# A gated delta-rule layer on one core: POOL's root moved into the block inverse, output projection, square section and gate moved within the slot

## The chip, the cores and the metric

The kernel runs on one core of a Trainium2 chip. The metric is the device time of that core in microseconds; the median of three runs of the kernel before is 2483.76 us (2482.94 to 2484.47). Engines are called by short names: PE (TensorE, with PEld for its weight loads), DVE (VectorE), ACT (ScalarE), POOL (GpSimd), SP (SyncE, which here only issues DMAs).

## The reference

Input x is 2 batches x 1024 tokens x 256 channels, fp32. One layer of linear attention with a delta rule, then a small linear layer; both are added to their input and layer-normalised. The attention:

```python
mixed = silu(causal_conv4(x @ Wqkv.T))                 # q, k: 16 heads of 128; v: 32 heads of 128
z, b, a = x @ Wz.T, x @ Wb.T, x @ Wa.T
beta = sigmoid(b);  g = -exp(A_log) * softplus(a + dt_bias)
q = l2norm(q) / sqrt(128);  k = l2norm(k)              # each q/k head serves two v heads
# for each token, per head:
state = state * exp(g)
delta = (v - state^T k) * beta
state = state + k delta^T
out   = state^T q
core = out * rsqrt(mean(out^2) + 1e-6) * norm_w * silu(z)
attn = core @ Wout.T
x = layernorm(x + attn);  x = layernorm(x + x @ (weight * scale).T + bias)
```

## The kernel before

**Tiling.** The token recurrence is computed in chunks of 128 tokens. For a chunk, the dependence of each token's delta on earlier ones is a unit lower-triangular 128x128 system M, and the products with the state, with M's inverse and with the decayed q-k products give the outputs and the next state. An item is one chunk of one q/k head: it has U = 4 units (2 batches x 2 value heads). There are 16 heads x 8 chunks = 128 items, and the loop's body, a slot, is run once for each; a slot works on several items at once: item t itself (m3: outputs and state), t+1 (m2: halves of the inverse), t+2 (mb: inverse of the 16x16 diagonal blocks on POOL) and t+3 (m1: projections, convolution, products of k and q). Three slots ahead of the loop fill this pipeline, with only the parts that exist by then.

**Order.** Each engine has its own body with its order written out by hand, and engines meet through semaphores (p_* set by PE, a_* by ACT, d_* by DVE, g_* by POOL). An engine takes its instructions in order, so a wait holds everything behind it. PSUM has eight banks, `bank(g)` is bank g mod 8, and many waits are there only because a bank is used again.

**PE's slot** (L321 to L483): QS, queries times state, bank 7 (L363); projections K and Q (L374, L379), Q waiting for the mp of the slot before and for `a_on`; X, the crossed products of the inverse, 64x64 tiles (L387); OT, transposes of the scaled output rows (`to_channels`, L394); KS, keys times state (L396); W, 64x64 (L400); projections V0, V1 (L407, L409); XO, 64x64 (L415); Z (L424); Y, `units(11)` (L435); N, `quarters`, 64x64 (L442); PY, `units(14)` (L447), which waits for ACT's copy ys of Y; transposes of k and q (L452); UP, the update product for the state, `units(15)` (L457); SQ, `quarters`, 64x64, the square section of the inverse (L462); KK, k times k and q (L467); VT, transposes of v (L475); WO, the output projection (`out_project`, L483), which waits for `d_o` (DVE's sum in os) and for the gate.

**ACT's slot** (L556 to L651): wo load once per head (L584, at the head of slot r = 1 in the first lap); first taps of k and q (L585); copies uf (L588); vt (L596); wx (L598); first taps of v (L599); tanh of kq (L603); a copy uf (L605); the scaled QS into os (L609); tanh of z (L613); ys (L615); three copies nn (L618 to L620); tanh of v (L624); the wh load once per head (L629); squares of k, q (L634) and of os (L640); the decays dec (L646); then, on POOL's `g_rstd`, the scaling of the output rows by the root (L650), which sets `a_on`.

**DVE's slot** (L734 to L831): vn (L770); convolution steps interleaved with si (L775) and dl (L781); the gate og (L785 calls `gate`, L834); silu of kq (L786), two steps, silu of z (L788); the sum os (L792, sets `d_o`); silu of v (L794); state (L799); the small chain tq, rec, eq, bp, wk, var (L803 to L818); kd (L821); mp (L828, sets `d_mp`); the addition of WO to acc (`add_output`, L839).

**POOL's slot** (L911 to L966): nkr and nk (L920, L923); gm (L928), which waits for `a_on`; on the arrival of `lanes` (L943) the inversion of 32 blocks of 16x16 by forward substitution, j = 1 to 14, a product (L953) and a subtraction (L957) each; the transposed copy (L961, sets `g_blk`); last the root, var to the power -1/2 (L966, sets `g_rstd`).

**SP's slot** (L233 to L281), in order: gr (L223); m_rows written from mp (L249, waits for `d_mp`); from_lanes twice (L256, waits for `g_blk`); lanes (L261, when m_rows has landed); eight loads into tu (L269, when from_lanes has landed), needed by Y; eight clears in mp (L276).

Of the kernel before, what the change touches and what calls it, by code (L numbers as in the profile page):

```python
# [10 lines left out]
P = 128  # L11
HID = 256
KT = HID // P
NB = 2
NV = 2
# [29 lines left out]
def build(nc, xwin, xtok, wall, wab, dtb, alog, normw, wout, fw, fscale, fbias, const, out):  # L45
    ctx = ExitStack()
    with ctx:
# [250 lines left out]
        def _(pe):  # L298
# [22 lines left out]
            def body(t, r, cx, loop):  # L321
# [58 lines left out]
                if do3:  # L380
# [12 lines left out]

                    to_channels(m3)  # L394

                    times_state(5, 0, p_ks)  # L396
# [62 lines left out]
                if do2:  # L459
                    pe.wait_ge(in_x, 16)  # L460
                    pe.wait_ge(a_n, m2 + 1)
                    quarters(0, 5, p_sq, (lambda u, h: nn[h, 0, u], lambda u, h: tu[h, e2, 1, u]),  # L462
                             (lambda u, h: nn[h, 1, u], lambda u, h: nn[h, 0, u]))
# [6 lines left out]

                pe.wait_ge(d_v, m1 + 1)
# [5 lines left out]

                if do3:
                    pe.wait_ge(d_o, m3 + 1)
                    if r == 1:  # L480

                        pe.wait_ge(in_wo, loop[0] * 16 + 32)
                    out_project(m3)  # L483

            def to_channels(m):

                pe.wait_ge(a_on, m + 1)
                for u in range(U):
                    last = nc.tensor.transpose(bank(8, U, P)[:, u], os_[:, u], ident)  # L489
                last.then_inc(p_ot, 1)  # L490
# [48 lines left out]
        def _(act):  # L539
# [16 lines left out]
            def body(t, r, cx, loop):  # L556
# [44 lines left out]
                act.wait_ge(d_cvk, m1 + 1)  # L601
                act.wait_ge(d_cvq, m1 + 1)
                nc.scalar.activation(kq[:, r1], ckq[:], ACT.Tanh, scale=0.5).then_inc(a_thkq, 1)  # L603
                if do3:
                    copy(uf[top, :, HB:P], by_unit(part(6, top, 1, 2)), p_xo, a_xo, m3)  # L605
                    act.wait_ge(p_ot, m3 + 1)
                    act.wait_ge(p_qs, m3 + 1)
                    for u in range(U):
                        nc.scalar.activation(os_[:, u], bank(7, U, P)[:, u], ACT.Copy,  # L609
                                             scale=si[:, r3, 2, u:u + 1]).then_inc(a_o1, 1)  # L610
                    act.wait_ge(d_og, m3 + 1)
# [4 lines left out]
                if do2:  # L616
                    act.wait_ge(p_n, m2 + 1)
                    nc.scalar.activation(nn[:, 0].rearrange("p u c -> p (u c)"), bank(5, 1, HB * U)[:, 0], ACT.Copy, scale=-1.0)  # L618
                    nc.scalar.activation(nn[top, 1].rearrange("p u c -> p (u c)"), part(0, low, 0, 1), ACT.Copy, scale=-1.0)
                    nc.scalar.activation(nn[low, 1].rearrange("p u c -> p (u c)"), part(0, top, 0, 1), ACT.Copy,  # L620
                                         scale=-1.0).then_inc(a_n, 1)
# [8 lines left out]

                act.wait_ge(p_qkt, m1 + 1)
# [32 lines left out]
        def _(dve):  # L664
# [69 lines left out]
            def body(t, r, cx, loop):  # L734
# [39 lines left out]
                conv((0, 1), (0, 2))  # L774
                nc.vector.tensor_tensor(si[:, r1], sc[:, m1], sc[:, m1], ALU.max).then_inc(d_si, 1)  # L775
                conv((0, 3), (1, 1), (1, 2))
# [6 lines left out]
                conv((2, 1), (1, 3), (3, 1), (2, 2), (3, 2))  # L783
                if do3:
                    gate(m3, (r + RING - 1) % RING)  # L785
                silu2(flat(kq[:, r1]), flat(ckq[:]), a_thkq, d_kq)  # L786
                conv((3, 3), (2, 3))
                silu2(zs[:, r1], bank(12, U, P), a_thz, d_z)  # L788
# [4 lines left out]
                wait(dve, p_vt, m1)  # L793
                silu2(flat(vch[:]), flat(cv[:]), a_thv, d_v)  # L794
                if do3:
                    dve.wait_ge(p_up, m3 + 1)
                    for u in range(U):
                        s_u = state[:, u // NV, u % NV]
                        nc.vector.scalar_tensor_tensor(s_u, s_u, si[:, r3, 4, u:u + 1], bank(15, U, P)[:, u],  # L799
                                                       ALU.mult, ALU.add).then_inc(d_s, 1)  # L800
# [5 lines left out]
                if do3:  # L806
                    nc.vector.scalar_tensor_tensor(by_batch(eq[:]), bc(tq[:, r3, NB:2 * NB], 2, NV), 4 * RMS_EPS * 4 * P,
                                                   by_batch(si[:, r3, 6, :]), ALU.mult, ALU.mult).then_inc(d_eq, 1)
# [4 lines left out]
                dve.wait_ge(d_bp, m1 + 1)  # L813
                nc.vector.tensor_tensor(wk[:], bp[:], si[:, r1, 3, :], ALU.mult).then_inc(d_wk, 1)
                if do3:
                    dve.wait_ge(d_eq, m3 + 1)
                    dve.wait_ge(a_sso, 4 * (m3 + 1))
                    nc.vector.scalar_tensor_tensor(var[:], sso[:], 4.0 / P, eq[:], ALU.mult, ALU.add).then_inc(d_var, 1)  # L818
                dve.wait_ge(d_wk, m1 + 1)
# [3 lines left out]
                    bc(by_batch(wk[:]), 3, P), ALU.mult).then_inc(d_kd, 1)  # L823

# [6 lines left out]
                if do3:  # L831
                    add_output(m3, loop[1] * RING + r)
# [75 lines left out]
        def _(pool):  # L908
            steps = 2 + 2 * (BLK - 2)

            def body(t, r, cx, loop):  # L911
# [18 lines left out]
                if steady or mb >= 0:  # L930
# [18 lines left out]
                    for j in range(1, BLK - 1):  # L949
                        n = BLK - 1 - j  # L950
                        part = prod[:, 0:n * j].rearrange("p (i c) -> p i c", i=n)
# [10 lines left out]


                if steady:
                    pool.wait_ge(d_var, m3 + 1)
                    nc.gpsimd.tensor_tensor(rstd[:], var[:], mhalf[:], ALU.pow).then_inc(g_rstd, 1)  # L966
# [80 lines left out]
```

## Time and profile before

| | |
|---|---|
| median of three runs | 2483.76 us |
| the profiled execution | 2484.12 us, span 2482.2 us |
| PE / PEld busy | 2381.9 us (96%) / 1949.9 us (79%) |
| DVE busy | 2065.0 us (83%) |
| ACT busy | 1831.5 us (74%) |
| POOL busy | 1698.9 us (68%) |
| mean granted clock of PE | 0.992 |
| chain that ended last | PE 74%, POOL 8%, ACT 6%, DMA 4% |

Busy time counts only instructions that do work; PE's are pipelined, so 96% doesn't say that PE is at its peak. A timeline row says when a group of instructions starts (us from the span's start), how long it lasts, and in brackets how long the engine was idle before it and what ended that.

### The profile page before, as it was taken

How to read it: one execution, taken by the hardware profiler on the slowest of the kernel's cores; microseconds unless marked ns; L12 is line 12 of the kernel's file. 1: busy time of each engine (PE TensorE's matmuls, PEld its weight loads, DVE VectorE, ACT ScalarE, POOL GpSimd, SP SyncE). 2: the span in 40 equal slices, each digit the busy share in tenths (PEclk: the TensorE clock that was granted, in tenths of full speed). 3: DMA queues.
4: the chain of work that ended last, by engine and by line, in shares of the span. 5: the costliest groups of instructions: out<-in, count | busy, mean ns of one | idle time of the engine just before them, and what ended most of it. 6: DMA issues, size and time to landing. Idle time of an engine off the chain costs nothing.

```text
span 2482.2 us, 79972 instructions
## 1 busy us (share of the span) xinstructions
PE 2381.9 (96%) x23918; PEld 1949.9 (79%) x23918; DVE 2065.0 (83%) x5470; ACT 1831.5 (74%) x6234; POOL 1698.9 (68%) x4565
## 2 busy tenths in 40 slices
PE   4799999999999999999999999999999999999996
PEld 3678787887878888788887888888888888888885
DVE  3788888888888888888888888888888888888888
ACT  1577777777777777777777777777777777777772
POOL 0677677776767767677677776767767777677774
PEclk9899999999999999999999999999999999999998
DMA  3212222212222221221222122121212222221121
GB/s 132 45 38 56 42 52 45 49 40 45 52 45 49 48 50 40 45 49 46 52 44 54 36 47 51 44 54 40 57 37 44 54 41 56 41 52 41 40 57 36
DMA packets 406620, 120.91 MB, mean 49 GB/s; under 512 B 307064, under 2 KB 384712, under 8 KB 406344
## 3 DMA queue, kind: packets, MB, share of 16 engines
q1 hardware_dynamic: 401992, 103.76, 19.1%
q10 hardware_dynamic: 4608, 16.91, 2.3%
q8 instruction: 9, 0.15, 0.0%
q14 instruction: 11, 0.09, 0.0%
HBM read 71.35 MB, written 44.90 MB: 47 GB/s over the span
## 4 chain that ended last, share of the span: by engine, by line
PE 74%; POOL 8%; ACT 6%; DMA 4%; issue 3%; DVE 3%; POOLq 1%; SPq 0%; ACTq 0%; DVEq 0%
PE bank L338 16%; PE bank L332 13%; PE bank L424 9%; PE bank L344 7%; PE bank L497 7%; PE bank L467 4%; POOL prod L953 3%; PE bank L357 3%; POOL tl L957 3%; PE bank L401 3%; PE bank L416 3%; PE bank L489 3%; PE bank L389 3%; DMA m_rows<-mp 2%; ACT ys L572 2%
## 5 line engine op out<-in xcount | busy, mean ns | idle before, releaser
L957 POOL TENSOR_TENSOR tl<-tl,prod 32x14 f32<-32x14 f32 (+6 forms) x1820 | 554.6, 305 | 142.6
L953 POOL TENSOR_TENSOR prod<-lanes,tl 32x14 f32<-32x14 f32 (+6 forms) x1820 | 474.9, 261 | 142.5
L338 PE MATMUL bank<-xw,wh 128*128 (+1 forms) x2096 | 529.8, 394 | 21.2 <-ACT os L650 15.4
L338 PEld LDWEIGHTS bank<-xw,wh 128*128 128x128 f32 x2096 | 380.3, 190 | 104.4 <-issue 37.4
L753 DVE SCALAR_TENSOR_TENSOR cv<-bank,wh,cv 128x256 f32<-128x256 f32 x786 | 343.7, 480 | 136.1 <-ACT cv L567 134.9
L753 DVE SCALAR_TENSOR_TENSOR ckq<-bank,wh,ckq 128x256 f32<-128x256 f32 x786 | 367.6, 481 | 24.6 <-ACT ckq L567 11.7
L943 POOL TENSOR_TENSOR tl<-lanes,cst 32x256 f32<-32x256 f32 x130 | 109.0, 839 | 302.4 <-DMA lanes<-m_rows 302.4
L650 ACT ACTIVATE os<-os,rstd 128x128 f32<-128x128 f32 x512 | 163.6, 390 | 175.6 <-POOL rstd L966 175.6
L424 PE MATMUL bank<-xw,wh 128*128 (+1 forms) x1048 | 262.4, 392 | 16.4 <-DVE ckq L753 7.1
L344 PE MATMUL bank<-state,kq 128*128 128x256 f32 x1024 | 263.5, 380 | 0.0
L497 PE MATMUL bank<-wo,og 128*128 128x256 f32 x1032 | 245.7, 381 | 0.9 <-DVE og L837 0.9
L928 POOL TENSOR_TENSOR gm<-gr,cst 128x512 f32<-128x512 f32 x131 | 166.3, 1270 | 113.8 <-ACT os L650 59.6
L828 DVE SCALAR_TENSOR_TENSOR mp<-bank,bp,dec 128x256 f32<-128x256 f32 x524 | 217.3, 478 | 23.4 <-ACT dec L646 21.4
L424 PEld LDWEIGHTS bank<-xw,wh 128*128 128x128 f32 x1048 | 187.8, 189 | 56.7 <-issue 26.2
L567 ACT ACTIVATE ckq<-bank,wh 128x256 f32<-128x256 f32 x262 | 123.7, 472 | 128.2 <-PE bank L338 128.2
L792 DVE TENSOR_TENSOR os<-os,bank 128x512 f32<-128x512 f32 x128 | 88.0, 687 | 150.6 <-PE bank L332 150.6
L572 ACT ACTIVATE uf<-bank 64x256 f32<-64x256 f32 x512 | 191.5, 374 | 28.2 <-PE bank L390 22.0
L497 PEld LDWEIGHTS bank<-wo,og 128*128 128x128 f32 x1032 | 187.1, 191 | 21.5 <-issue 1.1
L344 PEld LDWEIGHTS bank<-state,kq 128*128 128x128 f32 x1024 | 184.9, 191 | 19.9
L567 ACT ACTIVATE cv<-bank,wh 128x256 f32<-128x256 f32 x262 | 123.9, 474 | 101.4 <-PE bank L338 101.4
L646 ACT ACTIVATE dec<-gm,si 128x128 f32<-128x128 f32 x524 | 167.2, 401 | 0.0
L332 PEld LDWEIGHTS bank<-dl,uf 128*128 128x128 f32 x1024 | 123.9, 191 | 42.2 <-issue 37.2
(135 smaller groups left out, 5607.7 us busy)
## 6 DMA issues: line engine op xcount, KB each, us to landing
gr<-g_rows SPq DMA_DIRECT2D x132, 256.0 KB, 3.3
m_rows<-mp SPq DMA_DIRECT2D x130, 256.0 KB, 2.3
mp<-cst SPq DMA_DIRECT2D x1040, 4.0 KB, 1.8
tu<-from_lanes SPq DMA_DIRECT2D x1032, 8.0 KB, 1.7
wh<-wall ACTq DMA_DIRECT2D x16, 776.0 KB, 4.4
from_lanes<-tl SPq DMA_DIRECT2D x258, 32.0 KB
lanes<-m_rows SPq DMA_DIRECT2D x130, 32.0 KB, 1.9
wo<-wout ACTq DMA_DIRECT2D x16, 256.0 KB, 3.0
```

The source lines that it names most:

```text
L332: last = nc.tensor.matmul(bank(g, U, P)[:, u], left(u), right(u), start=True, stop=True)
L338: last = nc.tensor.matmul(bank(g, NB, WIN), w[:, n, k, :], xw[:, cx, k, :, :], start=k == 0, stop=k == KT - 1)
L344: last = nc.tensor.matmul(bank(g, NB, 2 * P)[:, b], kq[:, r3, b, n, :], state[:, b].rearrange("p v d -> p (v d)"), start=True, stop=True)
L424: last = nc.tensor.matmul(zb[:, v], w[:, 4 + v, k, :], xw[:, cx, k, :, TAPS - 1:WIN], start=k == 0, stop=k == KT - 1)
L497: last = nc.tensor.matmul(bank(22, NB, HID)[:, b], og[:, NV * b + v], wo[:, v, :], start=v == 0, stop=v == NV - 1)
L567: nc.scalar.activation(dst, bank(g, NB, WIN)[:, :, 0:P], ACT.Copy, scale=taps[:, TAPS * n:TAPS * n + 1]).then_inc(a_tap, 1)
L572: nc.scalar.activation(dst, src, ACT.Copy, scale=scale).then_inc(done, 1)
L646: nc.scalar.activation(dec[:, u], gm[:, u], ACT.Exp, bias=si[:, r1, 0, u:u + 1]).then_inc(a_dec, 1)
L753: nc.vector.scalar_tensor_tensor(dst, bank(g, NB, WIN)[:, :, i:i + P], taps[:, TAPS * n + i:TAPS * n + i + 1], dst, ALU.mult, ALU.add).the ...
L828: nc.vector.scalar_tensor_tensor(mp[:, r1, u], bank(20, 4, P)[:, 2 * (u // NV):2 * (u // NV) + 2], bp[:, u:u + 1], bc(dec[:, u], 1, 2), AL ...
L953: nc.gpsimd.tensor_tensor(part, bc(lanes[:, j, j + 1:], 2, j), bc(tl[:, 0, j, 0:j], 1, n), ALU.mult).then_inc(g_step, 1)
L957: nc.gpsimd.tensor_tensor(tl[:, 0, j + 1:, 0:j], tl[:, 0, j + 1:, 0:j], part, ALU.subtract).then_inc(g_step, 1)
```

## The change

Instructions change their place on four engines; nothing is added or removed. SP's part is unchanged.

- PE: keys times state before the transposes of the output rows; the output projection behind the update product; behind it KK, then the square section SQ, then VT at the slot's end.
- ACT: the scaled QS into os and the copy uf come before the tanh of kq; the tanh of v (and the wh load) before the three copies nn.
- DVE: the convolution steps in another order; the gate directly behind dl (value scaling); eq earlier; silu of kq behind silu of z; silu of v before the sum os; var before wk; the addition to acc before mp.
- POOL: the root stands inside the inversion, ahead of step j = 13, and waits for `d_var` there. After it come the two last steps and the transposed copy.

```diff
@@ PE
+                    times_state(5, 0, p_ks)
+
                     to_channels(m3)
-
-                    times_state(5, 0, p_ks)
...
                     units(15, p_up, lambda u: kd[:, r3, u], lambda u: ys[:, u])
 
+                if do3:
+                    pe.wait_ge(d_o, m3 + 1)
+                    if r == 1:
+
+                        pe.wait_ge(in_wo, loop[0] * 16 + 32)
+                    out_project(m3)
+
+                pe.wait_ge(d_z, m1 + 1)
+                for b in range(NB):
+                    last = nc.tensor.matmul(bank(20, NB, 2 * P)[:, b], kq[:, r1, b, 0, :],
+                                            kq[:, r1, b].rearrange("p n i -> p (n i)"), start=True, stop=True)
+                last.then_inc(p_kk, 1)
+
                 if do2:
                     pe.wait_ge(in_x, 16)
                     pe.wait_ge(a_n, m2 + 1)
                     quarters(0, 5, p_sq, (lambda u, h: nn[h, 0, u], lambda u, h: tu[h, e2, 1, u]),
                              (lambda u, h: nn[h, 1, u], lambda u, h: nn[h, 0, u]))
-
-                pe.wait_ge(d_z, m1 + 1)
...
                 last.then_inc(p_vt, 1)
-
-                if do3:
-                    pe.wait_ge(d_o, m3 + 1)
...
-                    out_project(m3)
@@ ACT
-                act.wait_ge(d_cvk, m1 + 1)
-                act.wait_ge(d_cvq, m1 + 1)
-                nc.scalar.activation(kq[:, r1], ckq[:], ACT.Tanh, scale=0.5).then_inc(a_thkq, 1)
-                if do3:
-                    copy(uf[top, :, HB:P], by_unit(part(6, top, 1, 2)), p_xo, a_xo, m3)
+                if do3:
                     act.wait_ge(p_ot, m3 + 1)
                     act.wait_ge(p_qs, m3 + 1)
                     for u in range(U):
                         nc.scalar.activation(os_[:, u], bank(7, U, P)[:, u], ACT.Copy,
                                              scale=si[:, r3, 2, u:u + 1]).then_inc(a_o1, 1)
+                    copy(uf[top, :, HB:P], by_unit(part(6, top, 1, 2)), p_xo, a_xo, m3)
+                act.wait_ge(d_cvk, m1 + 1)
+                act.wait_ge(d_cvq, m1 + 1)
+                nc.scalar.activation(kq[:, r1], ckq[:], ACT.Tanh, scale=0.5).then_inc(a_thkq, 1)
...
                     copy(ys[:], bank(11, U, P), p_y, a_y, m3, -1.0)
+                act.wait_ge(d_cv0, m1 + 1)
+                act.wait_ge(d_cv1, m1 + 1)
+                nc.scalar.activation(vch[:], cv[:], ACT.Tanh, scale=0.5).then_inc(a_thv, 1)
...
                 if do2:
                     act.wait_ge(p_n, m2 + 1)
@@ DVE
-                conv((0, 1), (0, 2))
+                conv((0, 1), (0, 2), (1, 1))
                 nc.vector.tensor_tensor(si[:, r1], sc[:, m1], sc[:, m1], ALU.max).then_inc(d_si, 1)
-                conv((0, 3), (1, 1), (1, 2))
+                conv((1, 2), (0, 3), (1, 3))
...
                                                        vt[:, r3, u], ALU.mult, ALU.subtract).then_inc(d_dl, 1)
-                conv((2, 1), (1, 3), (3, 1), (2, 2), (3, 2))
-                if do3:
                     gate(m3, (r + RING - 1) % RING)
+                conv((2, 1), (3, 1), (2, 2))
+                if do3:
+                    nc.vector.scalar_tensor_tensor(by_batch(eq[:]), bc(tq[:, r3, NB:2 * NB], 2, NV), 4 * RMS_EPS * 4 * P,
+                                                   by_batch(si[:, r3, 6, :]), ALU.mult, ALU.mult).then_inc(d_eq, 1)
+                conv((2, 3), (3, 2), (3, 3))
+                silu2(zs[:, r1], bank(12, U, P), a_thz, d_z)
                 silu2(flat(kq[:, r1]), flat(ckq[:]), a_thkq, d_kq)
-                conv((3, 3), (2, 3))
-                silu2(zs[:, r1], bank(12, U, P), a_thz, d_z)
+                wait(dve, p_vt, m1)
+                silu2(flat(vch[:]), flat(cv[:]), a_thv, d_v)
                 if do3:
                     dve.wait_ge(p_py, m3 + 1)
                     dve.wait_ge(a_o1, 4 * (m3 + 1))
                     nc.vector.tensor_tensor(os_[:], os_[:], bank(14, U, P), ALU.add).then_inc(d_o, 1)
-                wait(dve, p_vt, m1)
-                silu2(flat(vch[:]), flat(cv[:]), a_thv, d_v)
-                if do3:
                     dve.wait_ge(p_up, m3 + 1)
...
                     nc.vector.scalar_tensor_tensor(var[:], sso[:], 4.0 / P, eq[:], ALU.mult, ALU.add).then_inc(d_var, 1)
+                dve.wait_ge(d_bp, m1 + 1)
+                nc.vector.tensor_tensor(wk[:], bp[:], si[:, r1, 3, :], ALU.mult).then_inc(d_wk, 1)
...
                     bc(by_batch(wk[:]), 3, P), ALU.mult).then_inc(d_kd, 1)
+                if do3:
+                    add_output(m3, loop[1] * RING + r)
@@ POOL
                         n = BLK - 1 - j
+                        if steady and j == BLK - 3:
+                            pool.wait_ge(d_var, m3 + 1)
+                            nc.gpsimd.tensor_tensor(rstd[:], var[:], mhalf[:], ALU.pow).then_inc(g_rstd, 1)
...
-                if steady:
-                    pool.wait_ge(d_var, m3 + 1)
-                    nc.gpsimd.tensor_tensor(rstd[:], var[:], mhalf[:], ALU.pow).then_inc(g_rstd, 1)
```

## Rows read from the trace of the kernel before

**Rows 1.** totals of waits: engine, line <- what it waited for: us, times, longest

```profile
PE bank L338 <- ACT os L650: 15.4, 17, 1.3
```

**Rows 2.** timeline of ACT in an ordinary slot

```profile
1213.13 1.28 ACT L650 ACTIVATE os<-os,rstd 128x128 f32<-128x128 f32 x4 [1.33 <-POOL rstd L966]
1224.10 0.60 ACT L572 ACTIVATE ys<-bank 128x512 f32<-128x512 f32 x1 [0.42 <-PE bank L332]
```

**Rows 3.** timeline of ACT, first and last tanh of z in 128 slots

```profile
108.84 0.60 ACT L613 ACTIVATE zs<-bank 128x512 f32<-128x512 f32 x1 [0.23 <-PE bank L424]
...
2426.41 0.60 ACT L613 ACTIVATE zs<-bank 128x512 f32<-128x512 f32 x1 [0.23 <-PE bank L424]
```

**Rows 4.** timeline of PE and its weight loads, two slots that follow each other

```profile
1194.76 1.03 PE L344 MATMUL bank<-state,kq 128*128 128x256 f32 x4
...
1212.81 1.03 PE L344 MATMUL bank<-state,kq 128*128 128x256 f32 x4
1214.52 0.74 PEld L338 LDWEIGHTS bank<-xw,wh 128*128 128x128 f32 x4 [0.21 <-issue]
...
1222.91 0.97 PEld L332 LDWEIGHTS bank<-dl,uf 128*128 128x128 f32 x8 [0.32 <-issue]
1226.08 0.97 PEld L332 LDWEIGHTS bank<-ys,kd 128*128 128x128 f32 x8
...
1227.80 1.13 PE L467 MATMUL bank<-kq 128*128 128x256 f32 x4
1229.20 1.89 PE L497 MATMUL bank<-wo,og 128*128 128x256 f32 x8
1230.93 1.03 PE L344 MATMUL bank<-state,kq 128*128 128x256 f32 x4
```

**Rows 5.** timeline of PE, the query projection in a long slot

```profile
1160.26 1.12 PE L338 MATMUL bank<-xw,wh 128*128 x4 [0.85 <-ACT os L650]
```

**Rows 6.** timeline of ACT's DMA queue, the slot before the long one

```profile
1139.93 0.35 ACTq L584 DMA_DIRECT2D wo<-wout  x1
```

**Rows 7.** chain of waits through the same stretch: start, us, what

```profile
1140.18 3.37 DMA m_rows<-mp
```

**Rows 8.** page, DMA issues: KB each, median us to landing

```profile
m_rows<-mp SPq DMA_DIRECT2D x130, 256.0 KB, 2.3
tu<-from_lanes SPq DMA_DIRECT2D x1032, 8.0 KB, 1.7
```

**Rows 9.** timeline of POOL in an ordinary slot

```profile
1218.01 0.84 POOL L943 TENSOR_TENSOR tl<-lanes,cst 32x256 f32<-32x256 f32 x1 [2.19 <-DMA lanes<-m_rows]
...
1228.22 0.22 POOL L953 TENSOR_TENSOR prod<-lanes,tl 32x26 f32<-32x26 f32 x1
...
1230.20 1.01 POOL L966 TENSOR_TENSOR rstd<-var,mhalf 128x4 f32<-128x4 f32 x1
```

**Rows 10.** timeline of DVE in the same slot

```profile
1225.95 0.69 DVE L792 TENSOR_TENSOR os<-os,bank 128x512 f32<-128x512 f32 x1 [1.18 <-PE bank L332]
1226.68 0.69 DVE L760 SCALAR_TENSOR_TENSOR vch<-vch,cv 128x512 f32<-128x512 f32 x1
...
1229.01 0.16 DVE L818 SCALAR_TENSOR_TENSOR var<-sso,eq 128x4 f32<-128x4 f32 x1
...
1230.04 1.66 DVE L828 SCALAR_TENSOR_TENSOR mp<-bank,bp,dec 128x256 f32<-128x256 f32 x4 [0.22 <-ACT dec L646]
```

**Rows 11.** timeline of SP's DMA queue in the same slot

```profile
1213.60 0.40 SPq L249 DMA_DIRECT2D m_rows<-mp  x1
1216.94 3.64 SPq L269 DMA_DIRECT2D tu<-from_lanes  x8
```

**Rows 12.** timeline of ACT in the first filling slot

```profile
62.55 0.63 ACT L624 ACTIVATE vch<-cv 128x512 f32<-128x512 f32 x1
```

**Rows 13.** POOL's subtractions in the inversion: duration ns min/median/max

```profile
L957 POOL TENSOR_TENSOR tl<-tl,prod x1820: 206/267/871, 73.8 to 2432.4; 32x14 f32<-32x14 f32 x26, 32x44 f32<-32x44 f32 x26, 32x56 f32<-32x56 f32 x26, 32x36 f32<-32x36 f32 x26
```

**Rows 14.** timeline of PE in the first filling slot

```profile
62.57 0.66 PE L452 MATMUL bank<-cst,kq 128*128 128x128 f32 x4 [0.67 <-DVE cv L753]
```

More of the change, by code:

```diff
@@ L463, in body @@
                              (lambda u, h: nn[h, 1, u], lambda u, h: nn[h, 0, u]))
-                pe.wait_ge(d_z, m1 + 1)
-                for b in range(NB):
-                    last = nc.tensor.matmul(bank(20, NB, 2 * P)[:, b], kq[:, r1, b, 0, :],
-                                            kq[:, r1, b].rearrange("p n i -> p (n i)"), start=True, stop=True)
-                last.then_inc(p_kk, 1)
                 pe.wait_ge(d_v, m1 + 1)
@@ L476, in body @@
                 last.then_inc(p_vt, 1)
-                if do3:
-                    pe.wait_ge(d_o, m3 + 1)
-                    if r == 1:
-                        pe.wait_ge(in_wo, loop[0] * 16 + 32)
-                    out_project(m3)
             def to_channels(m):
@@ L615, in body @@
                     copy(ys[:], bank(11, U, P), p_y, a_y, m3, -1.0)
+                act.wait_ge(d_cv0, m1 + 1)
+                act.wait_ge(d_cv1, m1 + 1)
+                nc.scalar.activation(vch[:], cv[:], ACT.Tanh, scale=0.5).then_inc(a_thv, 1)
+                if steady and r == 0:
+                    with act.If(loop[1] > 0):
+                        act.dma_start(wh[:], wall[loop[0] + 1]).then_inc(in_w, 16)
                 if do2:
@@ L621, in body @@
                                          scale=-1.0).then_inc(a_n, 1)
-                act.wait_ge(d_cv0, m1 + 1)
-                act.wait_ge(d_cv1, m1 + 1)
-                nc.scalar.activation(vch[:], cv[:], ACT.Tanh, scale=0.5).then_inc(a_thv, 1)
-                if steady and r == 0:
-                    with act.If(loop[1] > 0):
-                        act.dma_start(wh[:], wall[loop[0] + 1]).then_inc(in_w, 16)
                 act.wait_ge(p_qkt, m1 + 1)
@@ L782, in body @@
                                                        vt[:, r3, u], ALU.mult, ALU.subtract).then_inc(d_dl, 1)
-                conv((2, 1), (1, 3), (3, 1), (2, 2), (3, 2))
+                    gate(m3, (r + RING - 1) % RING)
+                conv((2, 1), (3, 1), (2, 2))
                 if do3:
-                    gate(m3, (r + RING - 1) % RING)
+                    nc.vector.scalar_tensor_tensor(by_batch(eq[:]), bc(tq[:, r3, NB:2 * NB], 2, NV), 4 * RMS_EPS * 4 * P,
+                                                   by_batch(si[:, r3, 6, :]), ALU.mult, ALU.mult).then_inc(d_eq, 1)
+                conv((2, 3), (3, 2), (3, 3))
+                silu2(zs[:, r1], bank(12, U, P), a_thz, d_z)
                 silu2(flat(kq[:, r1]), flat(ckq[:]), a_thkq, d_kq)
-                conv((3, 3), (2, 3))
-                silu2(zs[:, r1], bank(12, U, P), a_thz, d_z)
+                wait(dve, p_vt, m1)
+                silu2(flat(vch[:]), flat(cv[:]), a_thv, d_v)
                 if do3:
@@ L805, in body @@
                 nc.vector.reciprocal(rec[:], tq[:, r1]).then_inc(d_rec, 1)
-                if do3:
-                    nc.vector.scalar_tensor_tensor(by_batch(eq[:]), bc(tq[:, r3, NB:2 * NB], 2, NV), 4 * RMS_EPS * 4 * P,
-                                                   by_batch(si[:, r3, 6, :]), ALU.mult, ALU.mult).then_inc(d_eq, 1)
                 dve.wait_ge(d_rec, m1 + 1)
@@ L812, in body @@
                                                ALU.mult, ALU.mult).then_inc(d_bp, 1)
-                dve.wait_ge(d_bp, m1 + 1)
-                nc.vector.tensor_tensor(wk[:], bp[:], si[:, r1, 3, :], ALU.mult).then_inc(d_wk, 1)
                 if do3:
@@ L830, in body @@
                         bc(dec[:, u], 1, 2), ALU.mult, ALU.mult).then_inc(d_mp, 1)
-                if do3:
-                    add_output(m3, loop[1] * RING + r)
             def gate(m, ring):
```

## The prediction, made before the changed kernel was run

> **What bounds the kernel now.** I read the totals of waits first, then one ordinary slot engine by engine, then a slot that is longer. Times inside a slot are counted from the start of PE's query-times-state product (QS), t = 0 at 1212.81.
>
> The totals of waits show PE idle for ACT's scaled output rows 15.4 us in all, 17 times [rows 1], though ACT itself idles 1.33 us before them in an ordinary slot, for POOL's root [rows 2]. So the late root is mostly hidden, and PE, which has no larger wait inside the loop, is what bounds an ordinary slot. The rows of z's tanh [rows 3] give the loop's pace: 127 slots in 2317.57 us, 18.249 each. PE's starts [rows 4] show two kinds of ordinary slot, 18.05 (1194.76 to 1212.81) and 18.12 (1212.81 to 1230.93). In the second kind the weights of the query projection (Q) are loaded at 1214.52, 0.21 after the loads of K end, because the scaled rows came only at 1214.41 [rows 2, 4].
>
> In the long slot Q starts at 1160.26 after 0.85 us of idleness, released by ACT's scaled rows [rows 5]. Its origin is a slot back: ACT's load of wo went out at 1139.93 [rows 6], 0.25 us before SP wrote m_rows at 1140.18, and that write took 3.37 us to land [rows 7] against a median of 2.3 [rows 8]. The lanes load waits for it, so POOL's inversion, and the root behind it, came 1.1 us late. This happens once per head, sixteen times. If every slot took 18.05, the loop would be shorter by 2317.57 - 127 x 18.05 = **25.2 us**. That is the whole prize.
>
> **POOL's root inside the inverse.** Now j = 13 starts at t = 15.41 (1228.22) and the root at 17.39, ending at 18.40 [rows 9]. Var starts at 16.20 [rows 10], and moved ahead of wk it ends at about 16.3. POOL reaches j = 13 at 15.7 (0.3 late, see below), waits 0.6 us there, and does the root from 16.3 to 17.3: 1.1 us earlier than now. The scaled rows follow by 1.1 us, to t = 0.5 of the next slot, where Q wants them at 1.5. The bubble of the 18.12 slots goes. In a long slot POOL reaches j = 13 at about 16.8; root to 17.8, rows at 1.0: still in time, so that stall goes too. The price: what is left of the inversion (17.39 - 15.41 = 1.98) now ends at 19.3 instead of 17.4. It has slack: SP sends from_lanes behind m_rows, whose issue alone takes 0.40 [rows 11], and that will be at about 19.7. Then nkr, nk and gm run about 0.9 later, all before the next lanes, for which POOL idled 2.19 us [rows 9].
>
> **Accumulation ahead of mp.** Now mp runs 17.23 to 18.89, and behind it comes the addition to acc, of the size of os's (0.69) [rows 10]. With the addition first, mp starts at about 17.5 (0.2 us of idleness before mp is filled) and ends at 19.2, **0.3 later**. KK, now behind the output projection, ends at 17.1, early enough. Waiting for mp are: Q of the next slot, at t = 1.5 against 1.15, not delayed; SP's m_rows, and behind it in SP's queue from_lanes, lanes, the eight tu loads and the eight clears: all 0.3 later. The last tu load goes out at 1220.58 and takes 1.7 to land; PE loads weights for the state product Y at 1222.91 [rows 4, 8, 11]. Slack 0.63, of which 0.3 is used. vn follows mp directly without the addition between, so it is 0.2 to 0.3 earlier.
>
> **Output projection behind the update product.** PE's own sum: the same products. WO lasts 1.73 (1229.20 to 1230.93) and KK about 1.0 wherever they stand. The changes between 64x64 tiles and the full array number ten per slot before and after; only their neighbours change. I bound this at -0.05 to +0.05 us per slot (KK, after a tiled group, lasts a little over QS, 1.13 against 1.03 for four 256-column products each, and half of that is the most that its new place may give or another's take [rows 4]) and take 0: +-6 us for the range. The new need: the sum in os must be there when the update product (UP) has loaded its weights, t = 14.24 [rows 4]. ACT ends ys at 11.89 [rows 2]; the v tanh (0.63 [rows 12]) now follows directly, to 12.58; DVE's v silu (0.69) 12.62 to 13.31; os (0.69), overlapping it by some 0.08 as successive rows do, ends at 13.92 [rows 10]. PE loaded weights 0.11 after ACT's rows [rows 2, 4], so WO could load at 14.03: **slack 0.2**. This is the tightest place of the change.
>
> What can eat it is POOL. The subtractions of its inversion (L957) have a median of 0.267 us and a longest of 0.871 [rows 13]; the difference, 0.60, is near a silu's 0.69. And v's silu starts at 1226.68, behind os's end at 1226.64, where other neighbours on DVE overlap by some 0.08 [rows 10]. Both read as one engine waiting for the other. The Trainium skill, page SBUF — State Buffer, section "Who interferes with whom", says a DVE instruction with two SBUF inputs and a GpSimd instruction that reads SBUF exclude each other for whole instructions. By that rule, the trace agrees: 0.60 us. From the rows alone v's silu may wait up to one POOL operation, 0.27, which would put os at 14.2 and WO 0.1 late.
>
> **Square section at the end.** SQ now ends near 17.7, its copies nn being ready at 13.7 (three copies behind v tanh, 0.6 later than now). vn needs it only at 19.2. Free.
>
> **Gate behind value scaling, conv order, silu order.** All on DVE, same instructions. The gate comes at about 6.4 instead of 9.2; its transpose comes 0.9 later than now, at 4.9: free. Silu of kq now ends at about 12.3, and its transposes are due on PE at 12.9: free by 0.5, hidden by the state product. eq (0.15) moves into idle time.
>
> **Before and behind the loop.** In the three filling slots nothing hides kq's silu: now the transposes start at 62.57 [rows 14]. The tanh of z is done at 62.55, where the next one starts [rows 12]; two silus of 0.69 end at 63.9: +1.3 us. It recurs in the second slot and partly in the third, where POOL's chain decides: bounds +1.3 and +3.9, taken +2.0. The last root behind the loop is 1.1 earlier, and nothing hides it: -1.1.
>
> **Sum.** The profiled execution took 2484.12 (span 2482.2), 0.36 over the median of 2483.76. 2484.12 - 25.2 + 2.0 - 1.1 = 2459.8, said as **2460**.
>
> **Rivals.**
> *B, the output projection waits a little.* v silu meets a POOL operation each slot, WO is 0.1 late: 127 x 0.1 = 12.7, so 2472.5. For it: three engines' phases meet within 0.1 us and repeat in every slot. Against: the silu of kq before it makes POOL stand, so POOL restarts in step with DVE.
> *C, the blocks come late.* POOL's inversion ends 1.9 us later. If it overshoots SP's turn by over 0.33, Y waits for tu. At 0.2 us per slot: +25, all the gain, 2485. Against: 0.4 us between 19.3 and 19.7, and 0.33 more.
> *D, slower.* The root (1.01 us) now starts on POOL the moment var is done, and DVE's next instruction is wk, with two SBUF inputs. If POOL gets there first, wk stands until 17.3, as the long subtractions stand for silus; kd, acc and mp end 1.0 later, at t = 2.15 of the next slot, and Q, due at 1.5, loses 0.65 plus the 0.1 of the signal: 127 x 0.75 = +95, 2555. It decides at wk starting later than about 0.05 behind var's end. Against: wk starts 0.08 after var *starts*, as neighbours do. The Trainium skill's page SBUF — State Buffer, same section, gives the lock to whoever issues first; by it too this hangs on the order alone.
> *E, the change doesn't remove the long slots.* The wo load then still delays m_rows, and something else of that chain, such as the tu loads, is late in its place. 16 slots keep their 1.05 us: 2460 + 17 = 2477. Against: wo goes out with the rows, now 1.1 us earlier, while m_rows is 0.3 later, so they should hardly meet.
>
> **Chances.** A 0.56; B 0.20; C 0.09; D 0.07; E 0.08. A measurement of this kernel can tell about 0.2% (5 us) from no change. Faster by more: A, B and half of E with some of its spread, 0.81. Within: half of C, the rest of E, 0.09. Slower: D and the bad end of C, 0.10. Range: A with its +-6 and the filling slots' bounds reaches down to 2453; upward B and most of E are taken in, to 2479; C and D are left out.
>
> **What would show it.** Right: every interval of z's tanh at 18.05, none over 18.3; no wait of Q for the scaled rows; POOL idle about 0.6 before the root; SP's m_rows 0.3 later in the slot; ordinary wo slots. Step by step: WO's weights with no idleness ahead of them (B otherwise); Y with none for tu (C); wk within 0.1 of var (D); m_rows' landing the same in the wo slot (E). The forecast is wrong if PE's interval stays at 18.12 or over without such a wait: then the order of products itself costs.

## The result, and the profile after

The changed kernel takes 2422.4 us (median of four runs, 2420.95 to 2422.88) against 2483.35 of the kernel before on the same chip: ratio 0.9753, interval 0.9736 to 0.9770. The forecast was 2460, the range 2453 to 2479: the sign was right, the size wrong by more than half of the gain. It gained 61 us where I had worked out a largest prize of 25.2 for the loop.

The head of the page after, span and PE's busy time:

```profile
span 2420.5 us, 79972 instructions
PE 2342.5 (97%) x23918; PEld 1960.2 (81%) x23918; DVE 2071.6 (86%) x5470; ACT 1806.6 (75%) x6234; POOL 1707.3 (71%) x4565
```

The first and the last tanh of z, as in [rows 3]:

```profile
109.75 0.60 ACT L614 ACTIVATE zs<-bank 128x512 f32<-128x512 f32 x1 [0.32 <-PE bank L424]
...
2366.41 0.60 ACT L614 ACTIVATE zs<-bank 128x512 f32<-128x512 f32 x1 [0.31 <-PE bank L424]
```

127 slots in 2256.66 us, 17.769 each against 18.249: the loop got 60.9 us shorter, so the whole gain is in it. An ordinary slot is 17.72 us, 0.33 below the 18.05 that I had taken for PE's own work.

Where do 0.33 us go? The chain of waits through PE's part of a slot is read group against group. Before (start, us, what; L489 is OT, L344 QS or KS, L424 Z, L332 the products Y, PY and UP, L357 SQ, L467 KK, L475 VT):

```profile
1216.29 0.59 PE bank L489 x4
1216.88 0.86 PE bank L344 x4
...
1220.92 0.07 issue
1221.00 1.99 PE bank L424 x8
1222.99 1.09 PE bank L332 x8
...
1227.24 0.62 PE bank L357 x32
1227.87 1.06 PE bank L467 x4
1228.93 0.44 PE bank L475 x4
```

After (L468 is KK, L482 VT; Z stands first, and of the three groups of L332 the first is Y, the second PY, the third UP; of the two of L344 the first is QS, the second KS):

```profile
1209.73 1.92 PE bank L424 x8
...
1211.66 0.91 PE bank L332 x8
...
1213.23 1.16 PE bank L332 x8
...
1214.83 0.89 PE bank L332 x8
1215.72 1.73 PE bank L497 x8
1217.45 0.86 PE bank L468 x4
1218.32 0.62 PE bank L357 x32
1218.94 0.59 PE bank L482 x4
1219.53 0.87 PE bank L344 x4
...
1222.78 1.06 PE bank L344 x4
1223.84 0.44 PE bank L489 x4
```

Four groups only exchange a surcharge: the first full-array group behind a 64x64 group lasts longer. KK falls from 1.06 to 0.86 and VT rises from 0.44 to 0.59; OT falls from 0.59 to 0.44 and KS rises from 0.87 (0.86 in the slot shown) to 1.06. Sum: -0.20 + 0.15 - 0.15 + 0.19 = -0.01. The gain is in two groups that the change moves nowhere on PE: **Z**, 1.99 and 0.07 of issue ahead of it, now 1.92 (-0.14), and **Y**, 1.09, now 0.91 (-0.18). Together with the -0.01 that is -0.33.

What these two waited for stands in DVE's timeline before. The last tap of q and the gate:

```profile
1220.38 0.48 DVE L753 SCALAR_TENSOR_TENSOR ckq<-bank,wh,ckq 128x256 f32<-128x256 f32 x1
1222.05 0.74 DVE L837 SCALAR_TENSOR_TENSOR og<-bank,nw,zs 128x512 f32<-128x512 f32 x1
```

and PE's weight loads for Z in the same slot; those for Y, at 1222.91, are in [rows 4]:

```profile
1220.99 1.59 PEld L424 LDWEIGHTS bank<-xw,wh 128*128 128x128 f32 x8 [0.20 <-issue]
```

The tap ends at 1220.86 and Z's weights load at 1220.99. The gate ends at 1222.79 and Y's load at 1222.91. All the slots of the trace give the same: Y's weights start 0.11 to 0.13 us behind the gate's end 127 times of 129, Z's 0.12 to 0.14 behind the tap's 127 times of 133 (the rest are at the two ends of the run). The profile books this idleness of PEld as "issue", with 0.32 and 0.20 us; groups 64x64 show such figures too (0.34 ahead of XO) with nothing late. In the changed kernel the last group of q's and k's taps and the gate end at 1206.80 and 1208.49,

```profile
1205.53 1.27 DVE L754 SCALAR_TENSOR_TENSOR ckq<-bank,wh,ckq 128x256 f32<-128x256 f32 x3
1207.75 0.74 DVE L836 SCALAR_TENSOR_TENSOR og<-bank,nw,zs 128x512 f32<-128x512 f32 x1
```

and the weights of Z and Y load without any idleness, 2.8 to 2.9 us after them:

```profile
1209.66 1.59 PEld L424 LDWEIGHTS bank<-xw,wh 128*128 128x128 f32 x8
1211.28 1.07 PEld L332 LDWEIGHTS bank<-dl,uf 128*128 128x128 f32 x8
```

The root went nearly as forecast. DVE's var and wk, then POOL's root:

```profile
1217.34 0.15 DVE L815 SCALAR_TENSOR_TENSOR var<-sso,eq 128x4 f32<-128x4 f32 x1
1217.45 0.16 DVE L817 TENSOR_TENSOR wk<-bp,si 128x4 f32<-128x4 f32 x1
```

```profile
1217.57 1.02 POOL L952 TENSOR_TENSOR rstd<-var,mhalf 128x4 f32<-128x4 f32 x1 [0.17 <-DVE var L815]
```

wk starts before var ends (1217.49), and the root 0.08 behind var's end, after 0.17 us of idleness. That idleness is 0.17 in 97 of 128 slots and 0.59 in 24; the forecast had 0.6 for every slot. The scaled rows are in time for Q in each slot. In the slot with the wo load (ACT's queue, then SP's, then POOL's lanes in the same slot)

```profile
1112.53 0.35 ACTq L584 DMA_DIRECT2D wo<-wout  x1
```

```profile
1114.20 0.40 SPq L249 DMA_DIRECT2D m_rows<-mp  x1
```

```profile
1118.62 0.85 POOL L942 TENSOR_TENSOR tl<-lanes,cst 32x256 f32<-32x256 f32 x1 [2.12 <-DMA lanes<-m_rows]
```

wo goes out 1.67 us ahead of m_rows where it was 0.25 [rows 6, 7], and POOL's idleness before the lanes is the usual 2.1. ACT waits with this load for the output projection (`p_wo`), which PE now does earlier in the slot. What is left once per head is a slot of 18.04, with idleness of 0.29 ahead of QS, called "issue", where the head's loop turns:

```profile
1095.19 0.73 PEld L344 LDWEIGHTS bank<-state,kq 128*128 128x128 f32 x4 [0.29 <-issue]
```

### The profile page after: what moved, and what is told of

The parts are those of the page before. It is cut to its first block, busy times and chain, and to the rows that moved or that the text cites. A ratio compares the mean times of both kernels' runs of the same rounds, so it can differ in the third digit from the quotient of the medians.

```text
span 2420.5 us, 79972 instructions
## 1 busy us (share of the span) xinstructions
PE 2342.5 (97%) x23918; PEld 1960.2 (81%) x23918; DVE 2071.6 (86%) x5470; ACT 1806.6 (75%) x6234; POOL 1707.3 (71%) x4565
## 4 chain that ended last, share of the span: by engine, by line
PE 91%; ACT 4%; DVE 2%; issue 1%; DMA 1%; POOL 1%; SPq 0%; POOLq 0%; DVEq 0%; ACTq 0%
PE bank L338 20%; PE bank L332 16%; PE bank L344 10%; PE bank L424 10%; PE bank L497 9%; PE bank L468 5%; PE bank L357 3%; ACT ys L572 3%; PE bank L401 3%; PE bank L416 3%; PE bank L482 3%; PE bank L389 3%; PE bank L452 2%; PE bank L489 2%; PE bank L305 1%
## 5 line engine op out<-in xcount | busy, mean ns | idle before, releaser
L959 POOL TENSOR_TENSOR tl<-tl,prod 32x14 f32<-32x14 f32 (+6 forms) x1820 | 530.1, 291 | 142.6
L955 POOL TENSOR_TENSOR prod<-lanes,tl 32x14 f32<-32x14 f32 (+6 forms) x1820 | 508.2, 279 | 132.5
L338 PEld LDWEIGHTS bank<-xw,wh 128*128 128x128 f32 x2096 | 388.8, 191 | 77.5 <-DVE mp L829 5.4
L754 DVE SCALAR_TENSOR_TENSOR cv<-bank,wh,cv 128x256 f32<-128x256 f32 x786 | 356.0, 481 | 94.4 <-ACT cv L567 89.6
L754 DVE SCALAR_TENSOR_TENSOR ckq<-bank,wh,ckq 128x256 f32<-128x256 f32 x786 | 344.4, 479 | 32.8 <-ACT ckq L567 17.0
L344 PE MATMUL bank<-state,kq 128*128 128x256 f32 x1024 | 278.1, 394 | 0.9
L424 PE MATMUL bank<-xw,wh 128*128 (+1 forms) x1048 | 260.9, 390 | 0.0
L497 PE MATMUL bank<-wo,og 128*128 128x256 f32 x1032 | 244.2, 379 | 0.9 <-DVE og L836 0.9
L829 DVE SCALAR_TENSOR_TENSOR mp<-bank,bp,dec 128x256 f32<-128x256 f32 x524 | 216.6, 476 | 0.0
L801 DVE SCALAR_TENSOR_TENSOR state<-state,si,bank 128x128 f32<-128x128 f32 x512 | 143.6, 342 | 82.3 <-PE bank L332 82.3
L424 PEld LDWEIGHTS bank<-xw,wh 128*128 128x128 f32 x1048 | 187.0, 188 | 30.7
L497 PEld LDWEIGHTS bank<-wo,og 128*128 128x128 f32 x1032 | 186.2, 190 | 21.1 <-issue 1.1
L344 PEld LDWEIGHTS bank<-state,kq 128*128 128x128 f32 x1024 | 174.2, 190 | 26.3 <-issue 4.4
L332 PE MATMUL bank<-ys,mp 128*128 128x128 f32 x1024 | 148.3, 288 | 8.0
```

What stands on the lines that cost most here:

```text
L332: last = nc.tensor.matmul(bank(g, U, P)[:, u], left(u), right(u), start=True, stop=True)
L338: last = nc.tensor.matmul(bank(g, NB, WIN), w[:, n, k, :], xw[:, cx, k, :, :], start=k == 0, stop=k == KT - 1)
L344: last = nc.tensor.matmul(bank(g, NB, 2 * P)[:, b], kq[:, r3, b, n, :], state[:, b].rearrange("p v d -> p (v d)"), start=True, stop=True)
L424: last = nc.tensor.matmul(zb[:, v], w[:, 4 + v, k, :], xw[:, cx, k, :, TAPS - 1:WIN], start=k == 0, stop=k == KT - 1)
L497: last = nc.tensor.matmul(bank(22, NB, HID)[:, b], og[:, NV * b + v], wo[:, v, :], start=v == 0, stop=v == NV - 1)
L754: nc.vector.scalar_tensor_tensor(dst, bank(g, NB, WIN)[:, :, i:i + P], taps[:, TAPS * n + i:TAPS * n + i + 1], dst, ALU.mult, ALU.add).the ...
```

## The experiments

All times are medians, and each ratio is taken against runs of the kernel before on the same chip. Those took 2483.6 us beside the root alone, the gate alone, q's tap alone and the three together; 2480.3 beside PE's order back, the late gate, the root back and the further step; 2483.9 beside the other four. The changed kernel's 2422.4 stands against 2483.35, so a run beside 2480.3 stands some 3 us higher against it by the ratios than by the medians. The theory: PE had three late signals in a slot (semaphores set only after PE could have gone on), the scaled rows (root), the gate ahead of Y, and q's last tap ahead of Z, and the change removes all three. The rival: the new order of PE's products is what is cheaper.

### Each of the three alone, and the three together

The root alone, in POOL's block inverse of the kernel before, ahead of the product of j = 13; its own lines at the slot's end go:

```diff
                         n = BLK - 1 - j
+                        if steady and j == BLK - 3:
+                            pool.wait_ge(d_var, m3 + 1)
+                            nc.gpsimd.tensor_tensor(rstd[:], var[:], mhalf[:], ALU.pow).then_inc(g_rstd, 1)
...
-                if steady:
-                    pool.wait_ge(d_var, m3 + 1)
-                    nc.gpsimd.tensor_tensor(rstd[:], var[:], mhalf[:], ALU.pow).then_inc(g_rstd, 1)
```

> Kernel before, POOL's root alone moved into the inversion ahead of j = 13. Theory 1 (PE waited for three signals: the scaled rows, the gate ahead of Y, the last tap of q ahead of Z; each part of the change removes one): only the waits for the scaled rows go, slots of 18.05 and one a head some 0.3 to 0.4 longer, about 2463 us. Theory 2 (the new order of PE's products is what made each slot 0.33 shorter): the same 2463. Theory 3 (the root alone did it all): about 2422.

Measured 2458.9 us (ratio 0.9898, 0.9882 to 0.9915). Slots of 18.04 to 18.06, 124 of them, with no long ones left but three of 18.3 to 18.7: -25 us, the 25.2 that the prediction had for this part. The wo load still meets m_rows here, 0.48 us ahead of it: POOL starts on the lanes a median of 5.33 us behind m_rows' issue in the sixteen wo slots, 4.42 in the others. The inversion is still 0.9 late there; the earlier root has room for it.

The gate alone, behind the four dl:

```diff
                                                        vt[:, r3, u], ALU.mult, ALU.subtract).then_inc(d_dl, 1)
-                conv((2, 1), (1, 3), (3, 1), (2, 2), (3, 2))
-                if do3:
                     gate(m3, (r + RING - 1) % RING)
+                conv((2, 1), (1, 3), (3, 1), (2, 2), (3, 2))
```

> Kernel before, the gate alone moved directly behind dl on DVE. Theory 1: Y's weights no longer load 0.12 us behind the gate's end, 0.18 us a slot less on PE, but the root's chain (mp's end to the scaled rows, 18.94 us, and from Q's weights to mp's end, 17.18 us: a loop over two slots) then binds at about 18.02 a slot and eats half: 2470 to 2477 us. Without that loop it would be 2483 - 127 x 0.18 = 2460. Theory 2: no change, 2483.

Measured 2473.6 (0.9957, 0.9940 to 0.9974), inside the expected 2470 to 2477. Its pace shows the loop over two slots. The tanh of z, five slots in a row:

```profile
1182.19 0.60 ACT L613 ACTIVATE zs<-bank 128x512 f32<-128x512 f32 x1 [0.22 <-PE bank L424]
1200.37 0.60 ACT L613 ACTIVATE zs<-bank 128x512 f32<-128x512 f32 x1 [0.23 <-PE bank L424]
1218.22 0.60 ACT L613 ACTIVATE zs<-bank 128x512 f32<-128x512 f32 x1 [0.23 <-PE bank L424]
1236.47 0.60 ACT L613 ACTIVATE zs<-bank 128x512 f32<-128x512 f32 x1 [0.22 <-PE bank L424]
1254.33 0.60 ACT L613 ACTIVATE zs<-bank 128x512 f32<-128x512 f32 x1 [0.23 <-PE bank L424]
```

18.18, 17.85, 18.25, 17.86: in the short slot PE is free of the gate, and the next one waits for the scaled rows. These hang on a loop over two slots: Q, then KK and mp, SP's m_rows and lanes, POOL's inversion and root, ACT's scaled rows, and Q again two slots on. The 109 slots without the long ones are 18.04 in the mean, against 18.02 by the sum of that loop.

Only q's last tap, (1, 3), ahead of dl:

```diff
-                conv((0, 3), (1, 1), (1, 2))
+                conv((0, 3), (1, 1), (1, 2), (1, 3))
...
-                conv((2, 1), (1, 3), (3, 1), (2, 2), (3, 2))
+                conv((2, 1), (3, 1), (2, 2), (3, 2))
```

> Kernel before, only the last tap of q on DVE ahead of dl. Theory 1: Z's weights no longer load 0.13 us behind that tap, 0.14 us a slot less on PE, about half of it eaten by the root's loop over two slots: 2472 to 2479 us. Theory 2: no change, 2483.

Measured 2484.0 (1.0000, 0.9990 to 1.0009): nothing, outside what theory 1 expected. The gate, and the weights of Z and Y behind it:

```profile
1204.62 0.74 DVE L837 SCALAR_TENSOR_TENSOR og<-bank,nw,zs 128x512 f32<-128x512 f32 x1
```

```profile
1203.42 1.59 PEld L424 LDWEIGHTS bank<-xw,wh 128*128 128x128 f32 x8
1205.47 0.63 PEld L332 LDWEIGHTS bank<-dl,uf 128*128 128x128 f32 x5 [0.46 <-issue]
```

Z's weights load without a wait now; Y's idleness grew from 0.32 to 0.46, and they still load 0.11 behind the gate's end (1205.36). The two waits lie one behind the other: taking away the first only lengthens the second. The expectation had missed this.

The three edits together, in the kernel before, and nothing else:

> Kernel before with the three together: root inside the inversion, gate behind dl, last tap of q ahead of dl; PE's order, ACT's order, the silus and the place of the addition stay as before. Theory 1: all of the gain, slots of 17.72, 2420 to 2430 us. Theory 2: 2463, since PE's order is the old one.

Measured 2417.0 (0.9729, 0.9713 to 0.9745), the slot 17.72. This decides between the two theories: PE's and ACT's old orders stand unchanged in it. All the other moves of the change together bring nothing beyond it; the whole change is 5 us slower (2422.4), and the two intervals of the ratio just overlap. The single effects are -24.6, -10.0 and +0.4, in sum -34; together they give -66.5.

The edits of the gate and of q's tap together, without the root's:

> Kernel before with the gate behind dl and the last tap of q ahead of dl, the root at its old place. The tap alone gave nothing, since Y behind Z then still waited for the gate, at an unchanged time. If that is so, with the gate out of the way the tap is worth something: by the root's loop over two slots (18.94 + 0.11 + 17.18 - 0.32) / 2 = 17.96 us a slot and the long slots on top, 2462 to 2470 us, below the gate's 2473.6. If the tap is worth nothing at all: 2473.6 again.

Measured 2463.0 (0.9917, 0.9901 to 0.9934), as expected: behind the gate's removal the tap is worth 10.6 us, with the root still at its old place. Most slots are of two kinds, 17.72 to 17.81 and 18.05 to 18.12; the 109 without the long ones are 17.92 in the mean, near the 17.96 of the loop, and 18 long ones last 18.7 to 19.4.

### The changed kernel with one part taken back

PE's whole body as in the kernel before (KS behind OT; SQ ahead of KK; the output projection last), with ACT, DVE and POOL as in the changed one. The last of the three moves:

```diff
-                if do3:
-                    pe.wait_ge(d_o, m3 + 1)
...
-                    out_project(m3)
...
                 last.then_inc(p_vt, 1)
+                if do3:
+                    pe.wait_ge(d_o, m3 + 1)
...
+                    out_project(m3)
```

> Changed kernel with PE's order of before (transposes of the rows ahead of keys times state; SQ behind UP, then KK, VT, and the output projection last); ACT, DVE and POOL as in the changed kernel. Theory 1: the products cost the same in either order, 2418 to 2430 us. Theory 2 (the order is worth 0.33 us a slot): about 2464.

Measured 2572.7 (1.0372, 1.0355 to 1.0390), 150 us above the changed kernel (154 by the ratios); neither theory had that. DVE's addition to acc (L842) and mp (L829):

```profile
1197.62 0.69 DVE L842 TENSOR_TENSOR acc<-acc,bank 128x512 f32 x1 [1.39 <-PE bank L497]
1198.23 1.65 DVE L829 SCALAR_TENSOR_TENSOR mp<-bank,bp,dec 128x256 f32<-128x256 f32 x4
```

PE's output projection, and Q of the next slot:

```profile
1195.57 1.89 PE L497 MATMUL bank<-wo,og 128*128 128x256 f32 x8
1199.94 1.15 PE L338 MATMUL bank<-xw,wh 128*128 x4 [0.73 <-DVE mp L829]
```

The addition, ahead of mp, waits 1.39 us for the projection that is last on PE again; mp ends at 1199.88, and Q idles 0.73 for it; the slots are 18.94 in the mean, 1.17 more than in the changed kernel. So I took back the addition too, behind mp:

```diff
-                if do3:
-                    add_output(m3, loop[1] * RING + r)
                 dve.wait_ge(p_kk, m1 + 1)
...
                         bc(dec[:, u], 1, 2), ALU.mult, ALU.mult).then_inc(d_mp, 1)
+                if do3:
+                    add_output(m3, loop[1] * RING + r)
```

> The run with PE's order of before (2572.7 us), and besides it the addition to acc on DVE behind mp again. Theory 1 (the loss there was the addition: ahead of mp it waits for the output projection, which stood last, and Q of the next slot waits for mp): the loss goes altogether and PE's order is worth nothing by itself, 2412 to 2426 us. Theory 2 (PE's order itself costs, by the full-array and tiled products next to each other): it stays above 2500.

Measured 2418.5 (0.9737, 0.9721 to 0.9754): the loss is gone whole. PE's old order comes out 4 us below the changed kernel; the two intervals overlap.

The same diff alone, with PE's new order kept:

> Changed kernel with the addition to acc behind mp again. mp and all DMAs behind it 0.3 us earlier, vn 0.3 later; by the theory neither is on PE's path: 2418 to 2424 us, no change. The other way: vn late for X, 2425 to 2435.

Measured 2421.2 (0.9747, 0.9731 to 0.9763): the addition ahead of mp is worth nothing here. This run and the one before it differ in PE's order alone and ran on one chip: 2421.2 (2420.9 to 2421.9) with the new order, 2418.5 (2417.0 to 2419.1) with the old one. Ordinary slots are 17.72 or 17.73 in both, and only the new order has the slots of 18.03 to 18.11 where the head's loop turns. The two moves belong together, though: the addition may stand ahead of mp only while the projection is not the last thing on PE. Ahead of KK it need not be; in the further step below it stands behind KK, and nothing is lost.

The gate of the changed kernel late again, from its place behind dl:

```diff
-                    gate(m3, (r + RING - 1) % RING)
...
-                conv((2, 3), (3, 2), (3, 3))
+                conv((2, 3))
+                if do3:
+                    gate(m3, (r + RING - 1) % RING)
+                conv((3, 2), (3, 3))
```

> Changed kernel with the gate on DVE behind the third tap of the first v tile instead of behind dl, so that it ends about 0.3 us later in the slot than the time at which Y's weights load now. Theory 1: Y's weights load 0.12 behind the gate's end in every slot and Y ends about 0.38 later: 2422 + 127 x 0.38 = 2470 us (2455 to 2485). Theory 2: no change, 2422.

Measured 2480.1 (0.9997, 0.9988 to 1.0007): 58 us for a gate that is late again (61 by the ratios), 0.46 a slot (18.18 against 17.72). The expectation had 0.38. DVE's gate and PE's weights:

```profile
1202.05 0.73 DVE L838 SCALAR_TENSOR_TENSOR og<-bank,nw,zs 128x512 f32<-128x512 f32 x1
```

```profile
1202.90 0.97 PEld L332 LDWEIGHTS bank<-dl,uf 128*128 128x128 f32 x8 [0.63 <-issue]
```

0.12 us behind the gate's end, as before. A late gate can thus be made at will, and every slot pays for it.

The root of the changed kernel back at the end of POOL's slot, the reverse of the first diff:

> Changed kernel with POOL's root back behind the inversion. Theory 1 with the root's loop over two slots: (18.94 + 0.11 + 17.18 - 0.32 + 0.3) / 2 = 18.1 us a slot, and the long slots are back: 2465 to 2482 us, so that the root's place is worth 40 to 60 here against 20 in the kernel before. If the parts simply add: 2422 + 20 = 2442.

Measured 2477.7 (0.9988, 0.9978 to 0.9997): the root's place is worth 55 us in the changed kernel (58 by the ratios) and 25 in the kernel before, as the loop over two slots says: 110 slots are 18.07 in the mean, against the 18.1 of the sum, and 17 long ones are back.

### A further step

With these three signals gone, PE's chain still has ACT's ys between Y and PY (0.61 us and 0.06 around it, of which N covers 0.62), and PY, 1.16, lasts 0.27 more than UP. k's and q's transposes can stand there.

With them go KK, ahead of the output projection, and DVE's silu of kq, ahead of that of z:

```diff
-                if do3:
-                    pe.wait_ge(a_y, m3 + 1)
-                    units(14, p_py, lambda u: mp[:, r3, u, 1, :], lambda u: ys[:, u])
...
                 last.then_inc(p_qkt, 1)
                 if do3:
+                    pe.wait_ge(a_y, m3 + 1)
+                    units(14, p_py, lambda u: mp[:, r3, u, 1, :], lambda u: ys[:, u])
...
-                silu2(zs[:, r1], bank(12, U, P), a_thz, d_z)
                 silu2(flat(kq[:, r1]), flat(ckq[:]), a_thkq, d_kq)
+                silu2(zs[:, r1], bank(12, U, P), a_thz, d_z)
```

> Changed kernel with k's and q's transposes on PE between N and PY, the silu of kq ahead of z's silu on DVE, and KK ahead of the output projection. PE now stands 0.2 us before PY's weights for ACT's ys; the transposes (0.44) would fill that: PY 1.16 to 0.89, 0.2 to 0.27 us a slot less: 2388 to 2400 us. Against it: os is ready later against PE, so the output projection may wait, and kq's silu may not be ready for the transposes: 2415 to 2440 then.

Measured 2400.0 (0.9675, 0.9659 to 0.9691), **the fastest of all**, some 20 us below the changed kernel (22 by the medians, 19 by the ratios). Its chain of waits (L332 Y; L357 N; L448 transposes; L332 x16 PY and UP; L461 KK; L497 WO):

```profile
1201.53 0.89 PE bank L332 x8
1202.42 0.62 PE bank L357 x32
1203.04 0.59 PE bank L448 x4
1203.63 1.79 PE bank L332 x16
1205.41 0.87 PE bank L461 x4
1206.28 1.73 PE bank L497 x8
```

The copy ys is no longer in it. PY with UP is 1.79 (1.16 + 0.89 before), while the transposes took over the surcharge behind N, 0.59 for 0.44.

The first part of this diff alone, the transposes between N and PY, in the kernel with the three edits:

> The kernel with the three moves alone (2417.0 us), and k's and q's transposes on PE between N and PY. In the changed kernel the same step took the slot from 17.72 to 17.55: 2417 - 127 x 0.17 = 2395 us (2390 to 2400). If the sum in os now holds the slot's end back, which PE's order of before hides, nothing shows; if the silu of kq is late for the transposes, 2400 to 2417.

Measured 2408.7 (0.9697, 0.9681 to 0.9713): 8 us of the expected 22. Its slots are 17.65, not 17.55. On its chain of waits X takes 0.11 more (0.04 of issue, then 0.27 for its first pair of products against 0.20 in the kernel of 2400.0). X may start late there because vn stands behind the addition, which in this kernel still follows mp. This reading was not tried by itself. If it holds, it is the one use found for the addition ahead of mp.

## Why the prediction was wrong, point by point

- **What failed is the step on the gate behind value scaling**, which was called free and so stood in the sum as nothing, and with it the sentence on the 25.2 us, "That is the whole prize". I asked when the gate could start, not who waits for it. PE's Y has `pe.wait_ge(d_og)` in its list of six waits, since N behind it writes the bank that the gate reads. The gate ended at t = 9.98 and Y's weights loaded at 10.10: I had the second number in [rows 4] and read its idleness of 0.32 as ordinary issue. The gate's move alone gave 10 us, and taking it back in the changed kernel cost 58.
- **The same for the order of the convolution steps**, in the same step of the prediction. Z waits for q's last tap. Alone that is worth nothing, behind the gate 10.6 us.
- **The floor of 18.05 was no floor.** The slot that I took for PE's own work held 0.32 us of such waits. 127 x 0.33 = 42 us are the part of the gain that was not in the sum.
- **The root was right in mechanism and size**: 25.2 forecast, 24.6 measured alone. Rival E didn't come, but the argument against it was wrong. The wo load does not go out well ahead of m_rows because of the earlier root: with the root alone it is 0.48 us ahead, and the inversion is 0.9 late. It is 1.67 ahead in the changed kernel through the earlier output projection, which the prediction didn't name. The long slots go in both, so what removes them is the room of the earlier root. In the changed kernel some 5 us come back, 0.32 once a head where its loop turns. Such slots appear in the runs that keep PE's order with VT last and in none of those with the projection last and no other loss (the root alone, the three, PE's old order with the addition behind mp). That the short VT leaves the turn uncovered is argued, not shown.
- **PE's order of products**: taken as 0 with +-6 us; it is +3 (2421.2 against 2418.5 on one chip), and it lies where the head's loop turns, not in the products. The bound held partly by luck: its basis, half of 1.13 - 1.03, was too small for a single group (0.15 to 0.20), and only the sum over the groups cancelled.
- **mp 0.3 later**: SP's m_rows goes out 1.17 us behind QS's start against 0.79, and by itself that is without effect, as said. But the addition's dependence on the projection's place was not priced; the run with PE's old order shows 150 us.
- **B and C didn't come**: the weights of the projection load straight behind those of UP, Y never waits for tu in ordinary slots. **D**: wk starts 0.04 before var's end, the root 0.23 after it starts, so the order was as argued. That POOL would stand 0.6 us there came true in 24 slots; in 97 it stands 0.17.
- **Filling slots +2.0**: the transposes came 1.7 later in the first, but the first tanh of the 128 only 0.9 (109.75 against 108.84). **End -1.1**: 0.42 of idleness against 1.48, so 1.06.

The transposes in the first filling slot, and of the last rows behind the loop:

```profile
64.27 0.63 PE L452 MATMUL bank<-cst,kq 128*128 128x128 f32 x4 [2.47 <-DVE kq L761]
```

```profile
2374.61 0.66 PE L489 MATMUL bank<-cst,os 128*128 128x128 f32 x4 [0.42 <-ACT os L651]
```

## What to carry to other kernels

Before a slot's best time is called an engine's own work, go through its waits one by one and subtract the producer's end from the start of the weights behind it: a difference that is the same in every slot, here 0.12 us, is a late signal, whatever the profile calls the idleness. The difference names the suspect; moving the producer, or making it late on purpose, shows what it costs. Waits in a row on one engine hide each other, so single removals say little: -25, -10 and 0 us alone were -66.5 together. And when work is moved to an earlier place on one engine, see that what it waits for comes early enough as well: the addition ahead of mp waited 1.39 us for a projection that stood last, and each slot took 1.17 more.

## What the runs showed of the hardware

The first full-array group behind a 64x64 group lasts 0.15 us longer for transposes (0.44 to 0.59) and 0.19 to 0.20 for products of 256 columns (0.86 or 0.87 to 1.06), and it is the neighbour that pays, whichever of them it is here: the four exchanges in the slot cancel. The Trainium skill's page TensorEngine Tiling (Array Packing), section "Key Properties", says that a change of the tiling mode drains TensorE; by that rule, the trace agrees, and the price here is those 0.15 to 0.20 us.
